# Output of a long-convolution kernel stored four heads at a time instead of two

**Profiler page.** One profiled execution on the slowest core, in us unless ns is written; L12 is line 12 of the kernel. 1 busy time (PEld: TensorE's weight loads), 2 busy tenths in 40 slices (PEclk: granted clock), 3 DMA queues, 4 the chain that ended last, 5 costly groups with the idle time before them and its releaser, 6 DMA issues.

```text
span 115.9 us, 2913 instructions
## 1 busy us (share of the span) xinstructions
PE 111.3 (96%) x1160; PEld 92.8 (80%) x1160; DVE 85.6 (74%) x215; ACT 41.8 (36%) x78; POOL 22.2 (19%) x58
## 2 busy tenths in 40 slices
PE   4989999999999999999999999999999999999991
PEld 4968788888888878788788888787888888889991
DVE  0168727798988879999989988050398989898862
ACT  5054802730860526993017990006201010110100
POOL 4024000040488888100003300003100000000000
DMA  1899998000000000000006089945599999998525
GB/s 65 189 355 290 425 432 331 17 8 0 0 0 0 3 0 0 3 6 0 0 11 226 5 255 278 282 101 226 134 310 281 363 388 398 399 382 334 206 97 181
DMA packets 10846, 20.23 MB, mean 175 GB/s; under 512 B 2192, under 2 KB 3248, under 8 KB 10416
## 3 DMA queue, kind: packets, MB, share of 16 engines
q1 hardware_dynamic: 10688, 19.98, 51.7%
q10 hardware_dynamic: 144, 0.07, 0.2%
HBM read 15.76 MB, written 5.59 MB: 184 GB/s over the span
## 4 chain that ended last, share of the span: by engine, by line
PE 92%; DMA 4%; DVE 1%; ACT 0%; SPq 0%; issue 0%
PE cv L830 11%; PE bank L780 10%; PE bank L783 9%; PE bank L782 9%; PE cv L832 6%; DMA w_f<-wt 4%; PE bank L766 4%; PE bank L794 3%; PE ps_h L738 3%; PE ps_h L744 3%; PE cv L722 3%; PE bank L796 3%; PE bank L795 3%; PE ps_h L741 3%; PE bank L770 3%; PE bank L773 3%
## 5 line engine op out<-in xcount | busy, mean ns | idle before, releaser
L780 PE MATMUL bank<-x_hi,w_hi 128*128 128x512 f32 x48 | 19.1, 398 | 0.0
L783 PE MATMUL bank<-x_lo,w_hi 128*128 128x512 f32 x48 | 18.7, 390 | 0.0
L782 PE MATMUL bank<-x_hi,w_lo 128*128 128x512 f32 x48 | 18.7, 390 | 0.0
L830 PE MATMUL cv<-x,g 128*64 128x256 f32 x120 | 18.5, 380 | 0.0
L376 ACT ACTIVATE x<-bank 128x512 f32<-128x512 f32 x16 | 9.6, 599 | 18.4 <-PE bank L796 17.2
L478 DVE TENSOR_TENSOR x_lo<-x,x_hi 128x512 fp32r<-128x512 f32 x16 | 12.6, 822 | 2.0 <-ACT x_hi L329 2.0
L606 DVE TENSOR_TENSOR cv<-cv,both 128x256 f32<-128x256 f32 x15 | 6.5, 433 | 9.3 <-PE cv L841 9.3
L314 POOL TENSOR_TENSOR x<-x 128x512 f32<-128x512 f32 x4 | 6.4, 1610 | 31.9 <-ACT x L376 31.9
L832 PEld LDWEIGHTS cv<-x,g 128*64 128x64 f32 x120 | 9.4, 137 | 3.6
L832 PE MATMUL cv<-x,g 128*64 128x128 f32 x120 | 12.0, 273 | 0.0
L611 DVE COPY_PREDICATED x<-mask,cv 128x512 f32<-128x512 int32 (+1 forms) x16 | 11.4, 718 | 0.5
(11 more groups left out here) (188 smaller groups left out, 207.9 us busy)
## 6 DMA issues: line engine op xcount, KB each, us to landing
g<-shifts SPq DMA_DIRECT2D x32, 256.0 KB, 6.7
y<-x SPq DMA_DIRECT2D x15, 256.0 KB, 6.3
x<-xt SPq DMA_DIRECT2D x3, 1024.0 KB, 8.5
shifts<-kpad SPq DMA_DIRECT2D x2, 640.0 KB, 4.1
x<-xt SPq DMA_DIRECT2D x4, 256.0 KB, 5.2
w_f<-wt SPq DMA_DIRECT2D x3, 256.0 KB, 5.2
w_f<-wt SPq DMA_DIRECT2D x2, 128.0 KB, 4.7
a_f<-at SPq DMA_DIRECT2D x1, 256.0 KB, 6.7
```

The lines of the kernel that those rows point to most:

```text
L780: T.matmul(bank[o][:], w_hi[:, k, P * o:P * (o + 1)], x_hi[:, t % 2, k], start=(k == 0), stop=False)
L782: T.matmul(bank[o][:], w_lo[:, k, P * o:P * (o + 1)], x_hi[:, t % 2, k], start=False, stop=False)
L783: last = T.matmul(bank[o][:], w_hi[:, k, P * o:P * (o + 1)], x_lo[:, t % 2, k], start=False, stop=False)
L830: T.matmul(acc[c0:c0 + HALF, i], g[:, slot, i, c0:c0 + HALF], xh, start=True, stop=False)
```

**Starting point.**

- time, median of 3 runs: 117.48 us (117.42 to 117.6)
- the profiled execution's own time: 117.73 us
- its span in the trace: 115.9 us
- granted TensorE clock, mean: 1.0
- PE / PEld / DVE / ACT / POOL busy: 111.3 / 92.8 / 85.6 / 41.8 / 22.2 us
- DMA packets, bytes: 10846, 20.23 MB
- queue of SyncE's transfers: 10688 packets, 51.7% of 16 engines' span

**Reference program.**

```python
x = x + (x @ W.T + 2.0 * lora(x, gates))           # B=64, H=32, L=512
K = 2 * einsum('hn,hnl->hl', Ct, exp(dtA * arange(L))).real
y = irfft(rfft(x, 2 * L) * rfft(K, 2 * L))[..., :L] + x * D[:, None]
x = x + y * (arange(L) < length[:, None])
```

**Change tried.** The output tensor in DRAM holds four heads in each row of a partition (4 KB) instead of two (2 KB). For the first 14 pairs (28 heads) SyncE stores only after every second pair, and then four heads, 512 KB, at once. The pair of heads 28 and 29, head 30 and the two halves of head 31 are stored one by one as before, at their places in the new layout.

```diff
+        FOURS = H // 2 - 2
...
                 h0, nh, _, o0, o1 = UNITS[n]
                 sp.wait_ge(s_sel, n + 1)
+                if n < FOURS and n % 2 == 0:
+                    return
+                if n < FOURS:
+                    h0, nh = h0 - 2, 4
                 o = x1(h0 // ROWS)[:, h0 % ROWS:h0 % ROWS + nh, o0:o1].rearrange("p h k b -> p h (k b)")
-                c0, c1 = (h0 % 2) * KB * B + o0 * B, ((h0 % 2) + nh - 1) * KB * B + o1 * B
-                sp.dma_start(y[h0 // 2][:, c0:c1], o).then_inc(s_y, 16)
+                c0, c1 = (h0 % 4) * KB * B + o0 * B, ((h0 % 4) + nh - 1) * KB * B + o1 * B
+                sp.dma_start(y[h0 // 4][:, c0:c1], o).then_inc(s_y, 16)
...
-            sp.wait_ge(s_y, 16 * len(UNITS))
+            sp.wait_ge(s_y, 16 * (len(UNITS) - FOURS // 2))
...
-            act.dma_start(y[H // 2 - 1][:, KB * B:KB * B + KB // 2 * B],
+            act.dma_start(y[H // 4 - 1][:, 3 * KB * B:3 * KB * B + KB // 2 * B],
...
-    y = nc.dram_tensor("y", (H // 2, P, 2 * KB * B), mybir.dt.float32, kind="ExternalOutput").ap()
+    y = nc.dram_tensor("y", (H // 4, P, 4 * KB * B), mybir.dt.float32, kind="ExternalOutput").ap()
```

More of the change, by code:

```diff
@@ L955 @@
     shifts = nc.dram_tensor("shifts", (SPREAD, H, KROW), mybir.dt.float32, kind="Internal").ap()
-    y = nc.dram_tensor("y", (H // 2, P, 2 * KB * B), mybir.dt.float32, kind="ExternalOutput").ap()
+    y = nc.dram_tensor("y", (H // 4, P, 4 * KB * B), mybir.dt.float32, kind="ExternalOutput").ap()
     build(nc, *args, kpad, shifts, y)
     r = run_bass_kernel_spmd(nc, [arrays], core_ids=[0])
-    out = r.results[0]["y"].reshape(H // 2, P, 2, KB, B)
+    out = r.results[0]["y"].reshape(H // 4, P, 4, KB, B)
     return np.ascontiguousarray(out.transpose(4, 0, 2, 3, 1).reshape(B, H, L))
```

**Forecast.** The prediction took TensorE to bound the kernel where the change acts, with slack in the loads and an unchanged tail. Its terms summed to 0, giving 117.45 us, no measurable change, range 117.0 to 117.9.

**Effect.** Run time went up by 0.52%.

| | before | after |
|---|---|---|
| time, median of 20 runs each | 117.55 us (116.98 to 118.25) | 118.25 us (117.41 to 119.89) |
| ratio to before, 95% interval | | 1.0052 (1.003 to 1.0074) |
| the profiled execution's own time | 117.73 us | 118.26 us |
| its span | 115.9 us | 116.4 us |
| DMA packets, bytes | 10846, 20.23 MB | 9838, 20.23 MB |

The change makes the kernel half a per cent slower.

A forecast was written before the change was run, and what follows sets the result against it.

The forecast's parts named there:

- TensorE sets the time where the change acts: From 95 to 100 us TensorE is busy for all of 5.00 us at full clock, so it bounds the kernel there.
- nothing on it waits for the transfers: From 95 to 100 us the DMA engines are saturated at 397 GB/s, but TensorE waits for none of it.
- the loads of the matrices have slack: Weight loads land in 6.7 us, slots are reused some 12 us after refill; landing sooner gains 0.
- the tail stays as it is: At the end, the 512 KB store issued about 110.6 is through before the last stores from about 112.6; change 0.
- the 0.65 us feared there: Slower case, chance 0.16: the 512 KB store still fills the engines and delays the last stores by 0.65 us: 118.1 us.
- the saturated transfers hold TensorE back a little, unseen: Faster case, chance 0.20: saturated DMA slows TensorE a little without showing in its busy time.
- longer runs to give some 0.3 us of that back: Faster case, chance 0.20: runs of 4 KB instead of 2 KB give back some 0.3 us of TensorE's hidden delay.
- a sum of 0: Whole kernel: gain from loads 0 and final store ending where it did; no measurable change, chance 0.64.

**Why the prediction was wrong.**

**The main cause.** TensorE's own code is a transfer too. While the loads of the Toeplitz matrices fill the DMA engines, the 16384-byte packet with TensorE's next 256 instructions starts over 4 us after TensorE has entered the block before, and TensorE stands still until 1.3 to 1.5 us after the packet's end. In the profiled executions the two weight loads at that boundary, instruction 1985, are 0.26 us apart before the change and 0.81 us after it. Those 0.55 us are, but for rounding, all by which the convolution grew, from 32.45 to 32.99 us between the first pair and the last product; the span grew by 0.4 us, from 115.94 to 116.36, as the first pair began 0.18 us sooner. That the stop is a late code fetch is shown: with 48 instructions put in front of TensorE's program it moved 24 products earlier in the work and stayed at the same instruction number. That the loads make it late is shown as well. With second loads of 16 columns instead of 512 that packet starts within 1.2 us and the stop is gone. The kernels with stores of four and of two heads then take 117.43 and 117.27 us, while the changed kernel beside them takes 118.06 and the one before 117.8.

**Step by step.**

- The prediction said that TensorE sets the time where the change acts and that nothing on it waits for the transfers. The first half holds. The second is the step that failed: it was read from busy times and from the loads' slack, and left out the code, for which TensorE waited. The kernel before already stopped there for some 0.2 us, with its code packet 4.01 us after entry where by estimate about 3.8 us would have been free, and its busy time of that microsecond was still 1.00.
- It said that the loads of the matrices have slack, some 12 us against 6.7 us to landing. That holds: they landed in 6.6 us after the change, and no engine waited for them.
- It said that the tail stays as it is, since the last 512 KB store is through before the last small ones. That holds, with nothing to spare: the last packet of the 512 KB store ends at 113.79 us, as the first of the next store starts. From ScalarE's last store to the end it was 2.10 us after and 2.05 before, and the 0.65 us feared there didn't come.
- It allowed that the saturated transfers hold TensorE back a little, unseen, and expected longer runs to give some 0.3 us of that back. The hold is real, but the sign was wrong. Runs of 4 KB are hardly cheaper: 159 ns a packet against two of 84 ns for the same bytes. And storing four heads at once takes the stores out of the stretches in between. From 95 to 100 us the rate fell from 397 to 341 GB/s.
- The range of 117.0 to 117.9 us was drawn around a sum of 0. The longer stop is a term that it lacked: 0.55 us in the two profiled executions, where the time went from 117.73 to 118.26 us. The median of 20 rose by more, 0.70 us, to 118.25 us. The stop varies: another execution of the changed kernel, of 119.28 us, stopped at three boundaries, by 0.28, 0.73 and 0.37 us.

**Which part of the change.** The new DRAM layout with stores of two heads took 117.68 us beside 117.9 us before (ratio 1.0002, 0.997 to 1.0033), no difference that the runs could tell. Stores of four heads in the old layout, in runs of 2 KB, took 118.35 us. By the medians it is the grouping; the interval of that run's ratio, 0.9981 to 1.0057, doesn't settle it alone.

**What stays open.** Why grouping lengthens the wait is argued, not shown: it makes longer stretches in which the loads run alone. What supports it is the run without the stores of 28 heads. There the loads run alone at 266 to 277 GB/s, the time is 118.86 us, and the one execution that was profiled, a long one of 119.98 us, stops at two boundaries, by 0.76 and 0.45 us. So it takes no store to hold the packet that long. Against it, one block earlier the changed kernel's packet waited less than that of the kernel before, 2.50 us against 3.30. How the DMA engines choose between a code packet and the loads isn't seen in a trace. Stores of two heads have the stop too, 0.54 us in one profiled execution of 118.25 us, and thin loads made the kernel before faster by 0.53 us, almost as much as the 0.63 us of the changed one. So that the change lengthens the stop on the average is argued from the times and from one or two profiles of each kernel. A cost of the four-head stores by themselves isn't excluded: the two kernels with thin loads differ by 0.16 us, and the intervals of their ratios to the kernel before, 0.9947 to 1.0011 and 0.9919 to 0.9986, overlap.

**What to carry to other kernels.**

When a transfer-bound stretch runs beside an engine that issues many short instructions, count the code among the loads: look in the trace for gaps put down to "issue" in the middle of a run without waits, and see whether they stand a multiple of 256 instructions apart. Where the code fetch is at its bound, a change of the transfers can cost time, even with fewer and larger packets and no wait on data anywhere. Be slow to gather stores that now run among loads, and judge such a change by many runs, since the stop differs from one execution to the next.

**What the runs showed of the hardware that was not expected.**

- Loads alone moved 266 to 277 GB/s with the DMA engines full, loads and stores together 363 to 399 GB/s. In the records a 2 KB packet took some 125 ns where only loads ran, without the stores of 28 heads, and 84 to 88 ns before the change from 95 to 105 us, with stores among the loads.
- A code packet started within 1.2 us of TensorE's entry into the block before while the engines had room, and 4.0 to 4.6 us after it late in the saturated stretch, ahead of the boundary at instruction 1985. On "Runtime: NRT & Kernel Launch", section "Instruction fetch mechanics", the Trainium skill calls the cost of a block boundary "mostly hidden"; here 0.2 to 0.8 us of it showed, as TensorE ran through 256 instructions in 6.2 us.
- An empty instruction that raises a semaphore is not free on TensorE: 48 of them stand 0.15 us apart in the trace, and TensorE's first product starts at 8.11 us instead of 1.65.
